# Rotary tables dropped, weights loaded where their low halves stay, and a new order of the first two stages, in a gated cross-attention kernel

**Trace summary.** The page is one execution under the profiler, slowest core; times in us unless marked ns, Lnnn a source line. Parts: engine busy times, 40 slices in busy tenths (PEclk is TensorE's granted clock), DMA queues, the critical chain, the costliest instruction groups (busy, mean ns, idle before and its releaser), DMA issues.

```text
span 483.9 us, 8517 instructions
## 1 busy us (share of the span) xinstructions
PE 435.1 (90%) x2678; PEld 329.0 (68%) x2678; DVE 390.4 (81%) x1137; ACT 151.5 (31%) x287; POOL 124.1 (26%) x128
## 2 busy tenths in 40 slices
PE   0146778999999999999999999999999999999997
PEld 0134248857896579748886689757984888558875
DVE  5979988989897989888997989798978883686062
ACT  0452521371026301360136202540237013610320
POOL 3473653040313122031214031212213111402100
PEclk9999898999999999999999999999999999999999
DMA  6775263200531044301530054103510153001001
GB/s 211 312 159 198 96 154 93 71 10 15 134 112 56 0 96 121 99 0 43 148 113 12 0 126 134 56 0 80 139 45 1 41 121 102 1 2 39 5 1 43
DMA packets 23445, 38.59 MB, mean 80 GB/s; under 512 B 4672, under 2 KB 11968, under 8 KB 23424
## 3 DMA queue, kind: packets, MB, share of 16 engines
q1 hardware_dynamic: 21888, 33.74, 25.3%
q10 hardware_dynamic: 1152, 4.19, 2.3%
q0 software_dynamic: 384, 0.39, 0.4%
HBM read 18.25 MB, written 4.19 MB: 46 GB/s over the span
## 4 chain that ended last, share of the span: by engine, by line
PE 37%; issue 23%; DVE 22%; ACT 7%; POOL 3%; SPq 3%; DMA 2%; DVEq 0%; PEldq 0%; PEld 0%; ACTq 0%; POOLq 0%
PE bank L426 15%; PE acc L426 14%; ACT probs L707 5%; PE bank L452 4%; POOL r_rms L1156 2%; PE bank L477 2%; DVE probs L879 2%; SPq L231 2%; DVE vecs L910 2%; ACT spread L755 1%; SPq L226 1%; DMA vecs<-in_kw 1%; DVE u_lo L957 1%; POOL probs L1147 1%; DMA k_stack<-roped 1%
## 5 line engine op out<-in xcount | busy, mean ns | idle before, releaser
L879 DVE CUSTOM_DVE_ANT_0 probs<-bank,const 128x128 f32<-128x128 f32 (+1 forms) x256 | 73.3, 351 | 8.9 <-PE bank L452 8.1
L1147 POOL TENSOR_SCALAR_AFFINE_SELECT probs<-probs 128x512 f32<-128x512 f32 x64 | 46.1, 755 | 93.8 <-ACT probs L707 93.7
L707 ACT ACTIVATE probs<-bank 128x512 f32<-128x512 f32 x96 | 49.1, 634 | 24.8 <-PE bank L513 24.8
L1156 POOL TENSOR_TENSOR r_rms<-r_rms,minus_half 128x1 f32<-128x1 f32 x16 | 21.5, 1346 | 128.6 <-DVE r_rms L993 128.6
L731 ACT ACTIVATE probs<-bank 128x512 f32<-128x512 f32 x32 | 19.1, 598 | 95.2 <-PE bank L426 95.2
L452 PE MATMUL bank<-k_stack,q_stack 96*128 96x256 f32 x256 | 41.5, 308 | 7.5 <-PEq L448 6.5
L452 PEld LDWEIGHTS bank<-k_stack,q_stack 96*128 96x128 f32 x256 | 37.2, 210 | 10.2 <-PEq L448 7.5
L426 PE MATMUL bank<-yT_hi,w_a_hi 128*128 128x256 f32 x256 | 41.7, 286 | 1.1 <-DVE maxima L879 1.1
L426 PE MATMUL bank<-yT_hi,w_a_lo 128*128 128x256 f32 x256 | 41.0, 282 | 0.0
L426 PE MATMUL bank<-yT_lo,w_a_hi 128*128 128x256 f32 x256 | 40.6, 281 | 0.0
L793 ACT CAST yT_hi<-bank 128x512 fp32r<-128x512 f32 x16 | 9.4, 588 | 97.9 <-PE bank L437 97.9
(11 more groups left out here) (129 smaller groups left out, 827.1 us busy)
## 6 DMA issues: line engine op xcount, KB each, us to landing
q_stack<-vecs SPq DMA_DIRECT2D x96, 128.0 KB, 2.3
x_next<-in_x SPq DMA_DIRECT2D x8, 512.0 KB, 3.5
x_res<-in_x SPq DMA_DIRECT2D x8, 512.0 KB, 3.4
out<-x_out SPq DMA_DIRECT2D x16, 256.0 KB, 2.1
k_stack<-roped SPq DMA_DIRECT2D x84, 32.0 KB, 1.9
probs<-in_weights ACTq DMA_DIRECT2D x3, 512.0 KB, 8.7
ctx_next<-in_ctx SPq DMA_DIRECT2D x8, 128.0 KB, 2.1
in_yT<-in_weights ACTq DMA_DIRECT2D x2, 512.0 KB, 6.9
```

What stands on the lines that cost most here:

```text
L707: nc.scalar.activation(to, bank("st", u)[:, :], ACT.Exp).then_inc(S["exp_done"], 1)
L879: dve.tensor_tensor_reduce(slot, ps[:, k * SEQ:k * SEQ + keys], mask[:, 2 * P - keys:2 * P], 1.0, LOWEST, ALU.add, ALU.max, maxima[:, t * ...
L1147: pool.affine_select(out=block_, in_=block_, compare_op=ALU.is_ge, fill=0.0, base=0, pattern=[[0, GROUP], [1, P]], channel_multiplier=-1). ...
L1156: pool.tensor_tensor(r_rms[:, t:t + 1], r_rms[:, t:t + 1], minus_half[:, 0:1], ALU.pow).then_inc(S["y_rooted"], 1)
```

**Timings so far.**

- time, median of 3 runs: 485.91 us
- the profiled execution: its own time, and its span: 485.69 us, 483.9 us
- TensorE matmul busy (PE): 435.1 us, 90%
- VectorE busy (DVE): 390.4 us, 81%
- ScalarE busy (ACT): 151.5 us, 31%
- GpSimd busy (POOL): 124.1 us, 26%
- mean granted TensorE clock: 0.993 of full speed
- chain that ended last: PE 37%, issue 23%, DVE 22%, ACT 7%, POOL 3%

**Computes.**

```python
q, k = rms_norm(layernorm(x)) * q_norm_w, rms_norm(ctx) * k_norm_w      # per row
q, k = q * cos + rotate_half(q) * sin, k * cos + rotate_half(k) * sin   # per head
attn = softmax(where(causal, q @ k.T / sqrt(32), -1e30)); o = (attn @ ctx) @ w_out.T
x = x + tanh(g_xattn) * o
y = layernorm(x)
vecs = einsum('arh,bsh->bsar', A, y)                  # 64 adapters of rank 16
routes = top4(norm(vecs)) / 4
v = einsum('bsa,bsar->bsr', routes, vecs)
x = x + tanh(g_ffn) * (y @ W.T + bias + einsum('bsa,ajr,bsr->bsj', routes, B, v))
```

**Patch.** The tables are gone: `rotate_queries` and `rotate_keys` multiply by the norm weight, the scale of the row and the cosine or sine in fused instructions (`scalar_tensor_tensor`), with cosine and sine broadcast over the heads. The rotated queries are put in their order of heads by the addition at the end. The raw weights of every piece are loaded to `w_in`, which lies at the same place as the low parts `w_lo`, so the split is in place, and no staging place has to come free. The space that the tables took is used for the vectors themselves. Norm weights, cosines and the constants are loaded by ScalarE's queue, the rows by SyncE's; the query stacks of the first batch are shared by SyncE and ScalarE while GpSimd issues the key stacks. Weight pieces 4 to 11 are asked for behind the query stacks, on ScalarE's queue. GpSimd splits pieces 3 to 11, VectorE 0 to 2. In stage ANX the keys of the second batch are rotated first, then half of its queries, the quotients of the first batch's first token tile, the other half, the other quotients, and the residual; TensorE transposes the second half of the queries and the keys behind the first output projection.

```diff
-        w_lo = {k: sb(f"w_{k}_lo", s, F32R) for k, s in w_shape.items()}
+        w_in, w_lo = {}, {}
+        for k, s in w_shape.items():
+            at = (nc.sbuf_base + 31) // 32 * 32
+            w_in[k] = sb(f"w_{k}_in", s)
+            w_lo[k] = nc.alloc_sbuf_tensor_at(f"w_{k}_lo", [P, *s], F32R, offset=at)
...
-        q_cos = sb("q_cos", [TILES, DIM])
-        q_sin = sb("q_sin", [TILES, DIM])
-        k_cos = sb("k_cos", [TILES, CTX])
-        k_sin = sb("k_sin", [TILES, CTX])
+        qw_b = sb("qw_b", [DIM])
+        kw_b = sb("kw_b", [CTX])
+        trig = sb("trig", [2, TILES, HD])
+        cos, sin = trig[:, 0, :, :], trig[:, 1, :, :]
...
         def load_weights(eng, c):
-            s = c % len(stage)
-            if c >= len(stage):
-                wait_split(eng, c - len(stage))
-            eng.dma_start(stage[s], a["weights"][c]).then_inc(S[f"w{s}_loaded"], 16)
+
+            eng.dma_start(w_part(w_in, c), a["weights"][c]).then_inc(S[f"w{c}_loaded"], 16)
 
         def split_lo(eng, c):
 
-            s = c % len(stage)
             eng.wait_ge(S["w_hi_done"], c + 1)
-            ins = eng.tensor_tensor(w_part(w_lo, c), stage[s], w_part(w_hi, c).bitcast(F32), ALU.subtract)
-            if c == X_OUT_LAST:
-                ins.then_inc(S["x_out_free"], 32)
-            else:
-                ins.then_inc(S["w_lo_by_pool" if c in LO_BY_POOL else "w_lo_by_dve"], 1)
...
+            eng.tensor_tensor(w_part(w_lo, c), w_part(w_in, c), w_part(w_hi, c).bitcast(F32), ALU.subtract
+                              ).then_inc(S["w_lo_by_pool" if c in LO_BY_POOL else "w_lo_by_dve"], 1)
...
-        def tables(eng, name, heads, w, to_cos, to_sin):
...
-                    sp.dma_start(trig, a["const"][:, CONST_COLS["cos"][0]:CONST_COLS["sin"][1]]
-                                 ).then_inc(S["trig_loaded"], 16)
-                    sp.dma_start(qw_b, a["qw"].broadcast_to([P, DIM])).then_inc(S["vectors_loaded"], 16)
-                    sp.dma_start(kw_b, a["kw"].broadcast_to([P, CTX])).then_inc(S["vectors_loaded"], 16)
-                    sp.dma_start(const[:, :], a["const"][:, 0:N_KEPT]).then_inc(S["const_loaded"], 16)
...
+                    sp.wait_ge(S["q_step"], due("q_step", 0, 5))
+                    load_rows(1)
+                    sp.wait_ge(S["k_step"], due("k_step", 0, 2))
+                    load_ctx(1)
+                    sp.wait_ge(S["k_lo_ready"], due("k_lo_ready", 0))
+                    sp.wait_ge(S["q_lo_ready"], due("q_lo_ready", 0))
+                    for g in (0, 2):
+                        stack_queries(sp, g)
+                    load_values(0)
+                    load_res(0)
+                    return
...
-                        wait_split(pe, 1)
+                        wait_split(pe, "o")
                     project(0)
+                    if here == "ANX":
+                        qk_transposed(1)
+                        qk_transposed(2)
                     project(1)
...
+                    act.dma_start(qw_b[:, :], a["qw"].broadcast_to([P, DIM])).then_inc(S["vectors_loaded"], 16)
+                    act.dma_start(trig[:, :, :].rearrange("p a t d -> p (a t d)"),
+                                  a["const"][:, CONST_COLS["cos"][0]:CONST_COLS["sin"][1]]
+                                  ).then_inc(S["trig_loaded"], 16)
+                    act.dma_start(kw_b[:, :], a["kw"].broadcast_to([P, CTX])).then_inc(S["vectors_loaded"], 16)
+                    act.dma_start(const[:, :], a["const"][:, 0:N_KEPT]).then_inc(S["const_loaded"], 16)
                     act.wait_ge(S["const_loaded"], 16)
-                    for c in range(len(stage)):
+                    for c in range(4):
                         load_weights(act, c)
-                    for c in range(3):
+                    act.wait_ge(S["gates_loaded"], 48)
+                    nc.scalar.activation(gates[:, :], gates[:, :], ACT.Tanh).then_inc(S["gated"], 1)
+                    high_queries(0)
+                    split_hi(0)
+                    high_queries(1)
+                    split_hi(1)
+                    high_keys()
+                    split_hi(2)
+                    act.wait_ge(S["k_lo_ready"], due("k_lo_ready", 0))
+                    act.wait_ge(S["q_lo_ready"], due("q_lo_ready", 0))
+                    for g in (1, 3):
+                        stack_queries(act, g)
+                    for c in range(4, len(W_PIECES)):
+                        load_weights(act, c)
+                    return
+                if here == "ANX":
+                    for c in range(3, 6):
                         split_hi(c)
-                if here == "ANX":
                     act.wait_ge(S["expand_loaded"], 16)
                     nc.scalar.copy(expand[:, :, :].rearrange("p j c -> p (j c)"), expand_f
                                    ).then_inc(S["expand_ready"], 1)
-                    act.wait_ge(S["gates_loaded"], 48)
-                    nc.scalar.activation(gates[:, :], gates[:, :], ACT.Tanh).then_inc(S["gated"], 1)
-                    for c in range(3, len(stage)):
-                        split_hi(c)
+                    split_hi(6)
+                    act.wait_ge(S["maxT_done"], due("maxT_done", 0))
+                    nc.scalar.mul(minus_max[0:TILES * HEADS, :].bitcast(F32R), bank("maxT", 0)[0:TILES * HEADS, 0:P],
+                                  -1.0).then_inc(S["minus_ready"], 1)
+                    for u in range(12):
+                        exponentials(u)
+                    high_queries(0)
+                    quotient_hi(0)
+                    split_hi(7)
+                    split_hi(8)
+                    quotient_hi(1)
+                    high_queries(1)
+                    high_keys()
+                    split_hi(9)
+                    high_y(0)
+                    split_hi(10)
+                    high_y(1)
+                    split_hi(11)
+                    return
...
-            def rotate_queries(n, t, part, after):
+            def rotate_queries(n, t, part, after, behind=None):
 
                 out = roped[:, t, :].rearrange("p (n g d) -> p g n d", n=GROUP, g=KV)
                 heads = lambda ap: ap.rearrange("p (g n d) -> p g n d", g=KV, n=GROUP)
+                scale = rms[:, 0, t:t + 1]
                 if part == 0:
+                    if t:
+                        dve.wait_ge(S["q_roped"], due("q_roped", n, t))
+                    dve.scalar_tensor_tensor(out=normed, in0=x_next[:, t, :], scalar=aggr[:, t, 0:1], in1=qw_b[:, :],
+                                             op0=ALU.subtract, op1=ALU.mult).then_inc(S["q_step"], 1)
                     if t == 0:
-                        wait(dve, "rooted", n)
-                    dve.tensor_scalar(normed, x_next[:, t, :], aggr[:, t, 0:1], rms[:, 0, t:t + 1],
-                                      ALU.subtract, ALU.mult).then_inc(S["q_step"], 1)
-                    wait(dve, "q_step", n, 4 * t + 1)
+                        dve.wait_ge(S["rooted"], due("rooted", n))
+                    if behind:
+                        dve.wait_ge(S[behind], due(behind, n))
+                    dve.wait_ge(S["q_step"], due("q_step", n, 4 * t + 1))
                     for s in range(2):
-                        dve.tensor_tensor(halves(product, s), halves(normed, 1 - s), halves(q_sin[:, t, :], s),
-                                          ALU.mult).then_inc(S["q_step"], 1)
+                        turn = sin[:, t, s * HD // 2:(s + 1) * HD // 2].unsqueeze(1).broadcast_to([P, HEADS, HD // 2])
+                        dve.scalar_tensor_tensor(out=halves(product, s), in0=halves(normed, 1 - s), scalar=scale,
+                                                 in1=turn, op0=ALU.mult, op1=ALU.mult).then_inc(S["q_step"], 1)
                 else:
                     if t == 0 and after:
                         for g in range(KV):
-                            wait(dve, f"stacked{g}", n - 1)
-                    dve.tensor_tensor(out, heads(normed), heads(q_cos[:, t, :]), ALU.mult).then_inc(S["q_step"], 1)
-                    dve.tensor_tensor(out, out, heads(product), ALU.add).then_inc(S["q_roped"], 1)
-
-            def rotate_keys(n):
+                            dve.wait_ge(S[f"stacked{g}"], due(f"stacked{g}", n - 1))
+                    turn = cos[:, t, :].unsqueeze(1).broadcast_to([P, HEADS, HD])
+                    each = normed.rearrange("p (h d) -> p h d", h=HEADS)
+                    dve.wait_ge(S["q_step"], due("q_step", n, 4 * t + 3))
+                    dve.scalar_tensor_tensor(out=each, in0=each, scalar=scale, in1=turn, op0=ALU.mult, op1=ALU.mult
+                                             ).then_inc(S["q_step"], 1)
+                    dve.wait_ge(S["q_step"], due("q_step", n, 4 * t + 4))
+                    dve.tensor_tensor(out, heads(normed), heads(product), ALU.add).then_inc(S["q_roped"], 1)
+
+            def rotate_keys(n, behind="q_roped"):
+
                 did, settle = chain(dve, "k_step", n)
```

(154 more changed lines are left out.)

222 lines of the change are left out of this document (90 added, 132 removed).

**Outcome.** Change in run time: +2.4%.

The changed kernel took 497.34 us (median of 4 runs, 497.02 to 498.23) beside 485.62 us before: a ratio of 1.0243, 95% interval 1.0225 to 1.0262. It is 11.7 us slower, where 474.0 us was forecast. The profiled execution has a span of 495.3 us, 11.4 us more than before.

What follows compares the result with a forecast made beforehand. The middle-batch loop was taken as TensorE-bound, with VectorE's program the chain before it; 7.5 + 0.5 + 3.4 + 1.5 - 1 = 11.9 us gained, so 485.9 becomes 474.0 us, range 468.0 to 480.5.

Steps and rivals of the forecast that it cites:

- the new order: Second stage: reordering brings the quotients and first output projection some us earlier; counted as 1.5 us gained.
- The first batch comes 7.5 to 8 us earlier: Before the first stacks: tables gone 3.9 us, key normalizations 4.0 us, dearer rotation about 0.4 us lost; 7.5 us, plus 0.5.
- the further loading queue: First batch's loads: three queues instead of two may add 0.5 us of gain.
- The fused rotation of the queries: First batch: fused form on 512 columns about 0.74 us against 0.54 us, about 0.4 us lost for two tiles.
- The 4 us at the key normalization: First batch: without GpSimd's key tables, two key normalizations costing 4.61 us give some 4.0 us back.
- a head start at the first stacks: Before the first stacks: 7.5 us, perhaps 0.5 us more, counted in full in the sum for the end time.
- Three splits off VectorE's chain, 3.4 us: Second stage: three low halves, 1.14 us each, leave VectorE's chain for GpSimd or VectorE's idle time; 3.4 us gained.
- The loop loses 1 us: Five loop rounds and two more stages: dearer rotation, about 0.2 us per tile, half on the chain; 1 us lost.
- The named way to a slower kernel: Weight pieces 4 to 11 come 12 us late, rotation costs 0.3 us a batch in the loop: 488 us; slower 0.04.

**Why the prediction was wrong.**

The forecast was 474.0 us, 11.9 us faster; the kernel takes 497.34 us, 11.7 us slower. The range of 468.0 to 480.5 us and the chance of 0.93 for faster were far too sure.

**The main cause, and the step that failed: the new order was counted as a gain of 1.5 us, and it cost 8.6 us together with the new place of four subtractions.** The forecast followed VectorE's chain; what is issued on SyncE's queue behind that chain was in no term of the sum. The new order of the second stage puts the low parts of the second batch's queries and keys behind the first batch's residual. So the 24 small transfers (32 and 128 KB) that stack them start at 74.8 us instead of 62.5 us, at about 0.62 us each on one queue, 16 us in all, and end in the loop's first round, where TensorE waited 8.5 us for them and for ScalarE's copy of the adapter vectors, which they gate. Beside it in time lies a second cost, in no term either: GpSimd's weight subtractions for the last four pieces moved into the same round, where they stretch VectorE's rotation of the next batch (two instructions took 5.04 us instead of 0.88 us). With the low parts alone moved back ahead of the residual the kernel took 494.17 us, 3.2 us less; with the four subtractions alone left out (ScalarE copied the raw weights instead, so the low part of B is missing) it took 497.29 us, nothing less; with both it took 488.70 us, 8.6 us less, and ScalarE's first copy of the feed-forward input in the loop's first round came as early as in the kernel before (124.42 against 124.93 us, 134.37 us with the whole change). Neither cost is visible in full until the other is gone.

**"The first batch comes 7.5 to 8 us earlier": near in size, wrong in reason.** The low parts of the first keys end 6.2 us earlier (19.4 against 25.6 us). Of the 8.0 us of the forecast, 1.8 us are missing. The vectors landed at 9.4 us, not earlier than the 8.9 us before, so the further loading queue gained nothing (0.5 us), and the rotation starts 3.4 us earlier and not 3.9 us. The fused rotation of the queries is 1.2 us dearer (6.4 us from its start to the key normalization, against 5.2 us) and not 0.4 us, since the products with cosine and sine grew too. The 4 us at the key normalization did come back, 4.68 us before and 0.61 us after, but were put down to the key tables that GpSimd builds; the kernel before with only the fused rotation, without those tables, still needed 4.80 us for it. It was GpSimd's first two weight subtractions (15.9 to 20.7 us there), and they could have been read from the timeline of the kernel before: the tables end at 12.9 us, the slow normalization starts at 18.0 us, beside a subtraction that starts at 17.6 us.

**The second step that failed: a head start at the first stacks was taken as time at the end.** It was carried through the second stage unchanged. By milestones, the changed kernel led by 6.2 us at the low keys; by 3.9 us at the first scores, since its stacks took 7.2 us instead of 4.9 us, with the query transfers over two queues and the key transfers on GpSimd's; by 2.2 us at the negated maxima, which stood 2.0 us behind ScalarE's copies of the expansion matrix and of a weight piece; and it was 0.7 us behind at the first product of scores and keys for the exponentials, since the transfers that carry the negated maxima to the stack took 4.7 us to land instead of 1.8 us, beside weights asked for late. When, in the kernel with both costs taken out, weight pieces 7 to 11 were asked for behind those transfers, 3.1 us came back (488.70 to 485.59 us). The rotation alone, put into the kernel before, left 0.3 us of its lead at the loop.

**"Three splits off VectorE's chain, 3.4 us": not realized.** VectorE then waited 3.6 us for the first product of the probabilities (48.7 to 52.3 us), so its freed time became waits.

**"The loop loses 1 us": right mechanism, size too small.** By the forecast's own figures (0.2 us for each of two tiles in seven stages, half of it on the chain) it would be 1.4 us and not 1. The scaling went from 0.54 to 0.74 us, and the others grew too: the products with the sine from 0.42 to 0.48 us, with the cosine from 0.69 to 0.75 us, the key normalization from 0.28 to 0.35 us; that is 4.5 us for the five batches of 120 to 420 us, and 6.3 us with the addition behind them (15.5 to 17.3 us). From the loop's first round to the last stage the time grew by 1.65 us with the rotation alone and by 1.8 us with the whole change: less than half of the dearer instructions reached the end, but of a larger sum than was forecast. The groups of the changed kernel's VectorE, 120 to 420 us:

```profile
L846 DVE SCALAR_TENSOR_TENSOR scratch<-scratch,rms,trig 128x256 f32<-128x256 f32 x20 | 8.8, 482 | 0.4
...
L855 DVE SCALAR_TENSOR_TENSOR scratch<-scratch,rms,trig 128x512 f32<-128x512 f32 x10 | 7.5, 750 | 0.2
L837 DVE SCALAR_TENSOR_TENSOR scratch<-x_next,aggr,qw_b 128x512 f32<-128x512 f32 x10 | 7.4, 744 | 0.0
...
L867 DVE SCALAR_TENSOR_TENSOR k_norm<-ctx_next,rms,kw_b 128x128 f32<-128x128 f32 x10 | 3.0, 345 | 0.0
```

**The named way to a slower kernel** (weights asked for late, so that square roots and negated maxima wait, 488 us) is a true effect of small size: the maxima stood 2.0 us behind ScalarE's copies, while the square roots started 1.4 us earlier than before (41.9 against 43.3 us). It isn't the main cause: the 8.6 us came back with the pieces asked for as late as ever. Asking for pieces 4 to 7 early, ahead of the first stacks, took 498.35 us; the first scores then came 5.1 us later.

What stays open: with both costs taken out and those loads late, the kernel equals the one before (ratio 0.9997). At the loop's first round it leads by 3.2 us (121.72 against 124.93 us), about half of the 6.2 us of the first batch, and the loop takes 2.1 us of that back. That kernel leaves out the low part of B, so it is a measurement and no kernel to use; one that does these four subtractions in a better place wasn't measured. Nor was it tried whether the query stacks of the first batch on one queue keep the 2.3 us that are lost between the low keys and the first scores, or whether the square roots, which wait for three subtractions on GpSimd (to 41.9 us), hide a further gain.

**What to carry to other kernels.**

Moving an operation later on one engine moves everything that is issued behind it: before costing a reorder, list for each value the longest train that starts when it is ready, here 24 transfers of 0.62 us, and put that value first. A head start counts only as far as the next thing that several engines and queues must deliver together; follow it from milestone to milestone. And work taken off the critical engine and given to a free one must be placed in time, since GpSimd's subtractions held up VectorE's rotation wherever they met it; two such costs side by side hide each other, so a test of one alone says nothing on the sum.

**What the runs showed of the hardware.**

GpSimd's subtractions held back certain VectorE instructions for about the length of one subtraction each. Two products of VectorE's rotation with the sine (128x256, SBUF operands only) took 0.88 us together alone, and 4.97 us, about 2.5 us each, while GpSimd did 128x1024 subtractions of 2.5 us, in the kernel with the low parts moved back. The maxima, which read PSUM and one SBUF operand, kept their 0.29 and 0.42 us beside the same work. The Trainium skill, "SBUF — State Buffer", section "SBUF: two separate sides", states that the two engines share a port pair under an exclusive lock, and that a VectorE instruction with two SBUF inputs contends with a GpSimd instruction that reads SBUF; the trace agrees, 4.97 us with and 0.88 us without the subtractions. It goes the other way too, by less: in the kernel before, two subtractions beside VectorE's low parts of the quotients took 5.19 us, and one by itself 2.37 us.

Two queues that issued small transfers at once slowed each other. On one queue three key transfers took 1.86 us to issue; with ScalarE's queue issuing beside it, the same three took 3.20 us. Query transfers suffered less (three took 1.8 to 1.9 us on SyncE's queue and 2.3 to 2.4 us on ScalarE's). The timeline of the changed kernel with the second batch's stacks shared by the two queues:

```profile
75.83 3.20 SPq L224 DMA_DIRECT2D k_stack<-roped  x3
76.44 2.87 ACTq L224 DMA_DIRECT2D k_stack<-roped  x3
```

The 24 issues took 10.7 us over two queues, against 16.0 us on one in the changed kernel and 15.1 us in the kernel before: a factor of 1.4 to 1.5 and not 2.

The granted clock fell behind TensorE's waits and came back with its work. In the changed kernel it was 0.50 from 75 to 80 us, where TensorE did nothing, 0.63 from 80 to 85 us, where it was busy for 4.6 us of 5, and 1.00 from 85 to 90 us and again from 100 us on, where it was busy throughout; 1.00 and 0.50 are the 2.4 and 1.2 GHz levels, and a value between is a mean over the stretch. Idleness alone didn't lower it: in the first 50 us it read 1.00, though TensorE was busy for 0 to 5 us of each 10.
